# One core, a hybrid block: the state's part of the output mixing as one f32r product of stacked high and low parts

## The chip, the cores and the metric

The kernel runs on one core of a Trainium2 chip, in one launch. The metric is the device time of that core in microseconds, as the median of several executions. The host only lays data out.

## The reference, cut to what matters

The input x is 2 batches of 1024 tokens of 128 numbers. Four residual steps follow one another: a linear attention, a mixture-of-experts feed-forward, a gated recurrence, and the same feed-forward again.

```
x = x + attention(layernorm(x))
x = x + ffn(layernorm(x))
x = x + recurrence(layernorm(x))
x = x + ffn(layernorm(x))

recurrence(z):  combined = z @ W_in + b_in              # 128 + 8 columns
                gate = sigmoid(combined @ W_g + b_g)    # 8 columns
                state[t] = gate[t] * state[t-1] + (1 - gate[t]) * combined[t, 128:]
                out = concat(combined[:, :128], states) @ W_out + b_out
```

The change concerns the last line only: what the 8 states (with a ninth row of ones that carries the biases) add to `out`.

## The kernel before, in words

The 2048 tokens are cut into 4 blocks of 512 columns (`BLK`), each of 4 tiles of 128. The feed-forward is run 8 times (`FFN_BLOCKS`), 4 blocks for each of the two layers. One run is a loop over 25 units of 128 hidden columns (`UNITS`). For each unit TensorE makes a gate product and an up product (lines 1259 and 1267) and, three units later (`LAG`), the down product of the unit (line 1271). Each is `times`, lines 1196 to 1204: three f32r matmuls of 512 columns, high by high, high by low, low by high. Between the products ScalarE does the silu (line 618) and the high part of the hidden values (line 595, `hid_high`), VectorE the product with the up part (line 971) and the weighting by the expert's weight (line 952), and GpSimd the low part of the hidden values (line 444).

All else in a run is a *side*: a generator that yields the unit after which its next piece is due. `beside` (line 281) is called at the end of each unit, on every engine's own queue, and runs the due pieces of each side in the order of the list. In the loop over the feed-forward runs 2 to 5 (lines 1018 and 1313) the list on VectorE and on TensorE is first `route(p + 1)`, the routing of the next run, then `recur(p - 2)`, the recurrence of block m = p - 2. So there are four recurrences. Their stages are numbered by unit on line 58 and 59 (`M_...`): the gate product after unit 13, the tanh and the gates on ScalarE after 14 and 15, the input term and the scan on VectorE after 17 and 18 (lines 928 and 934), the mixing on TensorE after 21 (`M_MIX`, lines 1179 to 1185), the residual sum on VectorE after 22 (line 937). The last stage of the routing on VectorE, the three casts to bfloat16 and the two remainders between them (lines 896 to 904), is due after unit 20 (`R_RANK[9]`).

The mixing of block m is, for each of 4 tiles, an f32 product of the normalised input `zT` with the folded weights `w_mix`, and an f32 product of the states `stT` with `w_mix_s`, added in the same PSUM bank. `stT` holds the states in rows 0 to 7, ones in row 8, zeros in the rest. TensorE waits for the scan only:

```
pe.wait_ge(scan_step, SCAN_STEPS * (m + 1))
...
last = nc.tensor.matmul(ps[:, PS_A, cols], stT[:, cols], w_mix_s[:, :], start=False, stop=True)
```

The weights of the mixing are folded once, after unit 18 of run 1 (`fold`, lines 906 to 915 on VectorE). At the start TensorE runs matmuls on a constant tile `filler` while it has nothing else to do (`fill`, line 1035).

Of the kernel before, what the change touches and what calls it, by code (L numbers as in the profile page):

```python
# [5 lines left out]
P = 128  # L6
# [21 lines left out]
SMALL = GATE_AT + SD  # L28
KVW = D + HEADS
# [29 lines left out]
M_GATE, M_SIG, M_G, M_SCAN, M_MIX, M_X = 13, 14, 15, (17, 18), 21, 22  # L59
F_FOLD, F_OUT = 17, 18  # L60
# [4 lines left out]
def hybrid_kernel(nc, A, out):  # L65
# [4 lines left out]
    with ctx:  # L70
        def sb(name, shape, dt=f32):
            return ctx.enter_context(nc.sbuf_tensor(name, shape, dt))

        def sem(name):
            return ctx.enter_context(nc.semaphore(name))
# [68 lines left out]
        stT = sb("stT", [P, BLK])  # L144
# [27 lines left out]
        filler = sb("filler", [P, BLK], bf16)  # L172
# [27 lines left out]
        def bank(b):  # L200
            return ps[:, b, :]

# [53 lines left out]
        u_copied = sem("u_copied")  # L256

# [9 lines left out]
        LOGIT_STEPS, ROUTE_STEPS, CW_SPLITS, SCAN_STEPS, FOLDED, PADDED = 4, 35, 2 * PARTS - 1, 2, 5, 4  # L267
# [10 lines left out]
        def started(steps):  # L278
            return [steps, next(steps)]
# [95 lines left out]
        def _(pool):  # L375
# [8 lines left out]
            nc.gpsimd.memset(ln_eps[:, :], LN_EPS).then_inc(pool_const, 1)  # L384
            nc.gpsimd.memset(cw_parts[:, :, :], 0.0)
            nc.gpsimd.memset(stT[:, :], 0.0).then_inc(padded, 1)
            nc.gpsimd.memset(w_mix_s[:, :], 0.0).then_inc(padded, 1)
            nc.gpsimd.memset(w_small[:, :], 0.0).then_inc(padded, 1)
            nc.gpsimd.memset(carry[:, :], 0.0).then_inc(carry_ready, 1)
            pool.wait_ge(padded, 1)  # L390
            nc.gpsimd.memset(stT[0:SD + 1, :], 1.0).then_inc(padded, 1)
# [27 lines left out]
            def route(r, late=False):  # L419
                yield LATE_RSTD if late else R_POW  # L420
                rstd(route_ln, r)
            def recur(m):
                yield M_POW
                pool.wait_ge(rec_ln.mv_ready, BT * (m + 1))
                nc.gpsimd.tensor_tensor(rec_neg_mean[:, :], rec_ln.mv[:, 0, :, 0], neg_one[:, :], ALU.mult).then_inc(neg_mean_ready, 1)
                rstd(rec_ln, m)
                pool.wait_ge(neg_mean_ready, m + 1)
                pool.wait_ge(rec_ln.rstd_ready, m + 1)
                nc.gpsimd.tensor_tensor(rec_shift[:, :], rec_neg_mean[:, :], rec_ln.of(rec_ln.rstd, m), ALU.mult)\
                    .then_inc(shift_ready, 1)  # L430
                yield M_MIX
                pool.wait_ge(scan_step, SCAN_STEPS * (m + 1))
                nc.gpsimd.tensor_tensor(carry[:, 0:1], stT[0:SD, BLK - 1:BLK], keep[:, ds(m, 1)], ALU.mult).then_inc(carry_ready, 1)
# [35 lines left out]
            ffn(1, [started(route(2))])  # L469
# [7 lines left out]
        def _(act):  # L477
# [92 lines left out]
            def recur(m):  # L570
                yield M_Z
                act.wait_ge(shift_ready, m + 1)
                for t in range(BT):
                    if t == BT // 2:
                        yield M_Z + 1
                    nc.scalar.activation(z[:, t, :], xcur[:, t, :], ACT.Identity, bias=rec_shift[:, t:t + 1],
                                         scale=rec_ln.of(rec_ln.rstd, m)[:, t:t + 1]).then_inc(rec_ln.z_ready, 1)
                yield M_OUT
                act.wait_ge(zm_turned, m + 1)
                nc.scalar.activation(zT[:, :], bank(PS_A), ACT.Copy).then_inc(zmT_ready, 1)  # L580
                yield M_SIG
                act.wait_ge(gate_ps, m + 1)

                nc.scalar.activation(thT, ps[GATE_AT:SMALL, PS_A, :], ACT.Tanh,
                                     bias=b_half[GATE_AT:SMALL, 0:1], scale=0.5).then_inc(thT_ready, 1)
                yield M_G
                act.wait_ge(thT_ready, m + 1)
                nc.scalar.activation(omgT, thT, ACT.Copy, bias=0.5, scale=-0.5).then_inc(g_gate_ready, 1)
                nc.scalar.activation(gT, thT, ACT.Copy, bias=0.5, scale=0.5).then_inc(g_gate_ready, 1)

# [39 lines left out]
            nc.scalar.activation(ident_bf[:, :], ident[:, :], ACT.Copy).then_inc(ident_ready, 1)  # L630
            act.wait_ge(centred_ps, 1)
# [34 lines left out]
        def _(dve):  # L666
# [239 lines left out]
            def fold():  # L906
# [7 lines left out]
                dve.wait_ge(folded, FOLDED - 1)  # L914
                nc.vector.tensor_scalar(b_half[:, :], b_small[:, :], 0.5, None, ALU.mult).then_inc(folded, 1)

            def recur(m):
# [16 lines left out]
                nc.vector.tensor_tensor_scan(stT[0:SD, :], gT, inT, carry[:, 0:1], ALU.mult, ALU.add).then_inc(scan_step, 1)  # L934
                yield M_X
# [93 lines left out]
        def _(pe):  # L1029
# [5 lines left out]
            def fill(dst_bank, n):  # L1035
                for _ in range(n):
                    nc.tensor.matmul(bank(dst_bank), filler[:, 0:P], filler[:, :], start=True, stop=True)
# [129 lines left out]
            def recur(m):  # L1167
# [12 lines left out]
                pe.wait_ge(scan_step, SCAN_STEPS * (m + 1))  # L1180
                for t in range(BT):
                    cols = slice(t * P, (t + 1) * P)
                    nc.tensor.matmul(ps[:, PS_A, cols], zT[:, cols], w_mix[:, :], start=True, stop=False)  # L1183
                    last = nc.tensor.matmul(ps[:, PS_A, cols], stT[:, cols], w_mix_s[:, :], start=False, stop=True)  # L1184
# [224 lines left out]
```

## Time and profile before

| | |
|---|---|
| median of 3 runs | 503.54 us (503.31 to 505.41) |
| the profiled execution's own time | 505.38 us |
| its span in the profile | 503.6 us |
| PE busy | 488.9 us, 97% |
| DVE, ACT, POOL busy | 75%, 60%, 64% |
| granted TensorE clock, mean | 0.995 |

The span is the time between the first and the last instruction of the profile; the 1.8 us between it and the execution's own time lie outside. PE is TensorE, PEld its weight loads, DVE VectorE, ACT ScalarE, POOL GpSimd, SP SyncE. PEclk is the granted clock as a share of full speed, so 0.50 is 1.2 GHz and 1.00 is 2.4 GHz. A row of the timeline gives the start, the duration, the engine, the line, the operation, what it wrote from what, and, in brackets, how long the engine sat idle before it and what released it. Durations of matmuls include their drain, so the distance from one start to the next tells what one costs in a stream.

### The profile page before, as it was taken

To read this page: it belongs to the slowest core of one execution; us is meant where nothing else is said; L and a number is where in the kernel's file an instruction comes from. 1 tells how busy PE (TensorE), PEld (TensorE's weight loads), DVE (VectorE), ACT (ScalarE), POOL (GpSimd) and SP (SyncE) were. 2 spreads that over 40 slices of the span, in tenths; PEclk is the share of its full clock that TensorE was granted. 3 is DMA by queue.
4 is the path that set the end of the run, shared out by engine and by line. 5 is a ranking of instruction groups with operands and counts; after the bars stand their busy time and mean duration, and the time that the engine had idled before them with its cause. 6 is when DMAs were issued, how large, how long until landed. Compare 5 with 4: busy or idle time off the path is not lost.

```text
span 503.6 us, 8352 instructions
## 1 busy us (share of the span) xinstructions
PE 488.9 (97%) x2305; PEld 393.8 (78%) x2305; DVE 378.3 (75%) x975; ACT 304.4 (60%) x567; POOL 321.7 (64%) x311
## 2 busy tenths in 40 slices
PE   8898898999999999999999999999999999999996
PEld 4765676888888887888888887888888888888884
DVE  6687776867778777968888777968888779856664
ACT  4766845556545676457665677457765665565553
POOL 6788896766546675567555675567555665656663
PEclk9999998999999999999999999999999999999999
DMA  8440000000000000000000000000000000000000
GB/s 287 120 131 28 1 25 1 0 3 0 1 0 2 1 1 1 2 1 0 0 0 0 0 0 0 0 0 0 0 0 0 22 0 2 0 21 22 0 2 21
DMA packets 9135, 8.77 MB, mean 17 GB/s; under 512 B 1795, under 2 KB 6932, under 8 KB 9108
## 3 DMA queue, kind: packets, MB, share of 16 engines
q1 hardware_dynamic: 8436, 7.99, 5.3%
q10 hardware_dynamic: 672, 0.46, 0.3%
q8 instruction: 12, 0.20, 0.1%
q14 instruction: 15, 0.12, 0.1%
HBM read 7.40 MB, written 1.05 MB: 17 GB/s over the span
## 4 chain that ended last, share of the span: by engine, by line
PE 89%; DVE 3%; POOL 3%; ACT 2%; issue 2%; POOLq 0%; DVEq 0%; ACTq 0%
PE ps L1198 26%; PE ps L1204 25%; PE ps L1203 25%; PE ps L1032 2%; PE ps L1202 1%; PE ps L1200 1%; PE ps L1146 1%; POOL hid_lo L444 1%; PE ps L1115 1%; PE ps L1218 1%; PE ps L1063 1%; PE ps L1184 1%; PE ps L1183 1%; PE ps L1073 1%; PE ps L1099 1%
## 5 line engine op out<-in xcount | busy, mean ns | idle before, releaser
L444 POOL TENSOR_TENSOR hid_lo<-hid_sb,hid_hi 128x512 fp32r<-128x512 f32 x199 | 257.1, 1293 | 161.8 <-ACT hid_hi L595 161.5
L971 DVE TENSOR_TENSOR act_sb<-ps,silu_sb 128x512 f32<-128x512 f32 x164 | 112.7, 687 | 64.5 <-PE ps L1204 31.3
L618 ACT ACTIVATE silu_sb<-ps 128x512 f32<-128x512 f32 x175 | 104.0, 595 | 94.3 <-PE ps L1204 93.3
L595 ACT ACTIVATE hid_hi<-hid_sb 128x512 fp32r<-128x512 f32 x200 | 125.2, 628 | 47.2 <-DVE hid_sb L952 39.2
L952 DVE TENSOR_TENSOR hid_sb<-ps,act_sb 128x512 f32<-128x512 f32 x166 | 113.2, 683 | 6.0 <-PE ps L1218 1.9
L1198 PE MATMUL ps<-xh,gate_proj_hi 128*128 128x512 f32 (+1 forms) x200 | 86.1, 431 | 0.9 <-ACT silu_sb L602 0.9
L1198 PE MATMUL ps<-xh,up_proj_hi 128*128 128x512 f32 (+1 forms) x200 | 81.2, 406 | 0.0
L1198 PE MATMUL ps<-hid_hi,down_proj_hi 128*128 128x512 f32 x200 | 78.6, 393 | 0.2 <-POOL hid_lo L444 0.2
L1204 PE MATMUL ps<-xh,up_proj_lo 128*128 128x512 f32 (+1 forms) x200 | 78.3, 391 | 0.0
L1203 PE MATMUL ps<-xl,up_proj_hi 128*128 128x512 f32 (+1 forms) x200 | 78.1, 390 | 0.0
L1204 PE MATMUL ps<-xh,gate_proj_lo 128*128 128x512 f32 (+1 forms) x192 | 75.1, 391 | 0.0
L1203 PE MATMUL ps<-xl,gate_proj_hi 128*128 128x512 f32 (+1 forms) x192 | 74.9, 390 | 0.0
L1204 PE MATMUL ps<-hid_hi,down_proj_lo 128*128 128x512 f32 x177 | 69.0, 390 | 0.0
L1203 PE MATMUL ps<-hid_lo,down_proj_hi 128*128 128x512 f32 x177 | 68.9, 389 | 0.0
L1198 PEld LDWEIGHTS ps<-xh,gate_proj_hi 128*128 128x128 f32 x200 | 37.7, 189 | 8.7 <-issue 2.2
L1198 PEld LDWEIGHTS ps<-hid_hi,down_proj_hi 128*128 128x128 f32 x200 | 37.7, 188 | 8.5 <-POOL hid_lo L444 0.6
L1204 PEld LDWEIGHTS ps<-xh,up_proj_lo 128*128 128x128 f32 x200 | 37.7, 188 | 8.2
L1203 PEld LDWEIGHTS ps<-xl,up_proj_hi 128*128 128x128 f32 x200 | 37.7, 189 | 7.9
L1198 PEld LDWEIGHTS ps<-xh,up_proj_hi 128*128 128x128 f32 x200 | 37.7, 189 | 7.3
L1204 PEld LDWEIGHTS ps<-xh,gate_proj_lo 128*128 128x128 f32 x192 | 36.0, 188 | 7.8
L1203 PEld LDWEIGHTS ps<-xl,gate_proj_hi 128*128 128x128 f32 x192 | 36.3, 189 | 7.3 <-issue 1.0
L1204 PEld LDWEIGHTS ps<-hid_hi,down_proj_lo 128*128 128x128 f32 x177 | 33.2, 188 | 7.1
(213 smaller groups left out, 585.2 us busy)
## 6 DMA issues: line engine op xcount, KB each, us to landing
stage<-gate_proj_dram SPq DMA_DIRECT2D x5, 320.0 KB, 3.3
stage<-up_proj_dram SPq DMA_DIRECT2D x5, 320.0 KB, 3.5
stage<-down_proj_dram SPq DMA_DIRECT2D x5, 320.0 KB, 3.1
out_dram<-xcur SPq DMA_DIRECT2D x4, 256.0 KB, 2.3
x_tok<-x_dram SPq DMA_DIRECT2D x3, 256.0 KB, 6.6
sin_t<-sin_dram SPq DMA_DIRECT2D x2, 256.0 KB, 5.0
x_tok<-x_dram ACTq DMA_DIRECT2D x1, 256.0 KB, 4.4
cos_t<-cos_dram SPq DMA_DIRECT2D x2, 128.0 KB, 4.1
```

Of the source, the lines that this page charges most:

```text
L444: nc.gpsimd.tensor_tensor(hid_lo[:, u % HBUF, :], hid_sb[:, u % 2, :], hid_hi[:, u % HBUF, :].bitcast(f32), ALU.subtract).then_inc(lo_read ...
L595: nc.scalar.activation(hid_hi[:, u % HBUF, :], hid_sb[:, u % 2, :], ACT.Copy).then_inc(hi_ready, 1)
L618: nc.scalar.activation(silu_sb[:, u % 2, :], bank(PS_G[u % 2]), ACT.Silu).then_inc(silu_ready, 1)
L952: nc.vector.tensor_tensor(hid_sb[:, u % 2, :], bank(PS_C), first_act(u) if first else act_sb[:, u % 2, :], ALU.mult)\
L971: nc.vector.tensor_tensor(dst, bank(PS_U[u % 2]), silu_sb[:, u % 2, :], ALU.mult).then_inc(told, 1)
L1032: last = nc.tensor.transpose(ps[:, dst_bank, t * P:(t + 1) * P], src(t), ident[:, :])
L1063: nc.tensor.matmul(ps[:, qkv_bank(a, t), 0:3 * D], a_zT[a][:, t * P:(t + 1) * P], w_qkv[:, :], start=True, stop=True).then_inc(qkv_ready, 1)
L1073: last = nc.tensor.matmul(ps[:, dst, 0:KVW], qk_a[:, t, 1, :], v_a[:, t, :], start=(t == 0 and a != 1), stop=(t == BT - 1 and a != 0))
L1099: last = nc.tensor.matmul(ps[:, dst, t * HEADS:(t + 1) * HEADS], q_t(b, t), kv[:, b // 2, D:KVW], start=True, stop=True)
L1198: nc.tensor.matmul(dst, W_hi[w][:, cols], hi, start=start, stop=False)
L1203: nc.tensor.matmul(dst, W_hi[w][:, cols], lo, start=False, stop=False)
L1204: return nc.tensor.matmul(dst, W_lo[w][:, cols], hi, start=False, stop=stop)
```

## The change

The states and the weights are each split in an f32r high part and the low remainder. Four groups of 9 rows stand at partitions 0, 32, 64 and 96 (`STACK`): for the states high, low, high, low; for the weights high, high, low, low. One f32r matmul over all 128 rows then adds the four products. ScalarE writes the two high groups after unit 19, VectorE the two low groups after unit 20, and TensorE's mixing, still after unit 21, waits for both instead of for the scan. The states lie in the first half of the sine table. GpSimd sets their ones row after unit 2 of run 1; the zeros of the two stacked tiles are copied by ScalarE at the start. `filler` has 128 columns instead of 512, and `fill` issues four matmuls of 128 for each of 512.

```
-M_GATE, M_SIG, M_G, M_SCAN, M_MIX, M_X = 13, 14, 15, (17, 18), 21, 22
-F_FOLD, F_OUT = 17, 18
+M_GATE, M_SIG, M_G, M_SCAN, M_HIGH, M_LOW, M_MIX, M_X = 13, 14, 15, (17, 18), 19, 20, 21, 22
+F_CLEAR, F_FOLD, F_OUT = 2, 17, 18
...
-        stT = sb("stT", [P, BLK])
+        stT = sin_t[:, 0:BT].rearrange("p t a d -> p (t a d)")
+        st_parts = sb("st_parts", [P, BLK], f32r)
+        w_parts = sb("w_parts", [P, D], f32r)
...
-        filler = sb("filler", [P, BLK], bf16)
+        filler = sb("filler", [P, P], bf16)
...
+        def part(tile, n):
+
+            return tile[n * STACK:n * STACK + SD + 1, :]
...
+            nc.gpsimd.memset(w_mix_s[:, :], 0.0).then_inc(padded, 1)
             nc.gpsimd.memset(cw_parts[:, :, :], 0.0)
-            nc.gpsimd.memset(stT[:, :], 0.0).then_inc(padded, 1)
-            nc.gpsimd.memset(w_mix_s[:, :], 0.0).then_inc(padded, 1)
...
-            pool.wait_ge(padded, 1)
-            nc.gpsimd.memset(stT[0:SD + 1, :], 1.0).then_inc(padded, 1)
...
+            def ones_row():
+                yield F_CLEAR
+                pool.wait_ge(rot_mul, 2 * NBLK * BT)
+                nc.gpsimd.memset(stT[0:SD + 1, :], 1.0).then_inc(padded, 1)
...
+                yield M_HIGH
+                act.wait_ge(scan_step, SCAN_STEPS * (m + 1))
+                act.wait_ge(x_ready, NBLK + m)
+                for n in (0, 2):
+                    nc.scalar.activation(part(st_parts, n), stT[0:SD + 1, :], ACT.Copy).then_inc(st_high, 1)
...
+            act.wait_ge(padded, 1)
+            for t in range(BT):
+                nc.scalar.activation(st_parts[:, t * P:(t + 1) * P], w_mix_s[:, :], ACT.Copy).then_inc(parts_zero, 1)
+            nc.scalar.activation(w_parts[:, :], w_mix_s[:, :], ACT.Copy).then_inc(parts_zero, 1)
             act.wait_ge(centred_ps, 1)
...
-                dve.wait_ge(folded, FOLDED - 1)
+                dve.wait_ge(parts_zero, BT + 1)
+                dve.wait_ge(folded, 2)
+                for n in (0, 1):
+                    nc.vector.tensor_copy(part(w_parts, n), w_mix_s[0:SD + 1, :]).then_inc(folded, 1)
+                dve.wait_ge(folded, 6)
+                for n in (2, 3):
+                    nc.vector.tensor_tensor(part(w_parts, n), w_mix_s[0:SD + 1, :], part(w_parts, 0).bitcast(f32), ALU.subtract)\
+                        .then_inc(folded, 1)
...
+                yield M_LOW
+                dve.wait_ge(st_high, 2 * (m + 1))
+                for n in (1, 3):
+                    nc.vector.tensor_tensor(part(st_parts, n), stT[0:SD + 1, :], part(st_parts, 0).bitcast(f32), ALU.subtract)\
+                        .then_inc(st_low, 1)
                 yield M_X
...
-                for _ in range(n):
-                    nc.tensor.matmul(bank(dst_bank), filler[:, 0:P], filler[:, :], start=True, stop=True)
+                for m in range(n * BT):
+                    nc.tensor.matmul(ps[:, dst_bank, m % BT * P:(m % BT + 1) * P], filler[:, :], filler[:, :], start=True, stop=True)
...
-                pe.wait_ge(scan_step, SCAN_STEPS * (m + 1))
+                pe.wait_ge(st_high, 2 * (m + 1))
+                pe.wait_ge(st_low, 2 * (m + 1))
...
-                    last = nc.tensor.matmul(ps[:, PS_A, cols], stT[:, cols], w_mix_s[:, :], start=False, stop=True)
+                    last = nc.tensor.matmul(ps[:, PS_A, cols], st_parts[:, cols], w_parts[:, :], start=False, stop=True)
```

What the edits do to the queues shows at two places. The first is VectorE's queue around the end of unit 20 of a run in the loop. Before, in the order of the program (a line in the middle left out where it repeats):

```order
L952 TENSOR_TENSOR hid_sb<-ps,act_sb 128x512 [waits lo_ready,act_ready]
L957 REGISTER_ALU
L971 TENSOR_TENSOR act_sb<-ps,silu_sb 128x512 [waits hid_ready,u_ready,silu_ready]
L804 REGISTER_ALU
L899 CAST cw_parts<-ps 128x4x16 [waits route_step]
...
L899 CAST cw_parts<-ps 128x4x16 [waits cw_split]
L900 REGISTER_ALU
L950 REGISTER_ALU [waits cw_split]
L952 TENSOR_TENSOR hid_sb<-ps,act_sb 128x512 [waits lo_ready,act_ready]
```

And in the changed kernel, the same place (L983 is the old L952, L1002 the old L971, L918 the old L899):

```order
L983 TENSOR_TENSOR hid_sb<-ps,act_sb 128x512 [waits lo_ready,act_ready]
L988 REGISTER_ALU
L1002 TENSOR_TENSOR act_sb<-ps,silu_sb 128x512 [waits hid_ready,u_ready,silu_ready]
L823 REGISTER_ALU
L918 CAST cw_parts<-ps 128x4x16 [waits route_step]
...
L918 CAST cw_parts<-ps 128x4x16 [waits cw_split]
L919 REGISTER_ALU
L962 REGISTER_ALU [waits cw_split]
L964 TENSOR_TENSOR st_parts<-sin_t,st_parts 9x512 [waits st_high]
L964 TENSOR_TENSOR st_parts<-sin_t,st_parts 9x512
L981 REGISTER_ALU
L983 TENSOR_TENSOR hid_sb<-ps,act_sb 128x512 [waits lo_ready,act_ready]
```

The two subtractions stand behind the third cast and ahead of the next unit's weighting. The second place is TensorE's queue at the mixing, before:

```order
L1183 MATMUL ps<-w_mix,zT 128x128 [waits scan_step]
L1184 MATMUL ps<-w_mix_s,stT 128x128
L1183 MATMUL ps<-w_mix,zT 128x128
L1184 MATMUL ps<-w_mix_s,stT 128x128
```

and in the changed kernel:

```order
L1215 MATMUL ps<-w_mix,zT 128x128 [waits st_low,st_high]
L1216 MATMUL ps<-w_parts,st_parts 128x128
L1215 MATMUL ps<-w_mix,zT 128x128
L1216 MATMUL ps<-w_parts,st_parts 128x128
```

The order of the eight products is the same; the first of them now waits for the two subtractions and the two copies.

## Rows read from the trace of the kernel before

**Rows 1.** The page: busy time of each engine, and the granted clock in 40 slices.

```profile
PE 488.9 (97%) x2305; PEld 393.8 (78%) x2305; DVE 378.3 (75%) x975; ACT 304.4 (60%) x567; POOL 321.7 (64%) x311
...
PEclk9999998999999999999999999999999999999999
```

**Rows 2.** Busy time by stretch: stretch, length, then each engine's busy us, last PEclk, DMA.

```profile
160.00:440.00 280.00, 280.00 (x1321) 229.70 (x1320) 223.48 (x568) 176.73 (x326) 173.13 (x155) 1.00 0.00 1
```

**Rows 3.** Timeline of PE around the mixing of the second block (m = 1).

```profile
267.77 0.39 PE L1204 MATMUL ps<-hid_hi,down_proj_lo 128*128 128x512 f32 x1
268.00 0.38 PE L1183 MATMUL ps<-w_mix,zT 128*128 128x128 f32 x2
268.22 0.39 PE L1184 MATMUL ps<-w_mix_s,stT 128*128 128x128 f32 x2
...
269.70 0.48 PE L1198 MATMUL ps<-xh,gate_proj_hi 128*128 x1
```

**Rows 4.** Timeline of DVE in the same block, unit 20 and the start of 21.

```profile
266.08 0.69 DVE L952 TENSOR_TENSOR hid_sb<-ps,act_sb 128x512 f32<-128x512 f32 x1
266.69 0.68 DVE L971 TENSOR_TENSOR act_sb<-ps,silu_sb 128x512 f32<-128x512 f32 x1
267.29 0.21 DVE L899 CAST cw_parts<-ps 128x64 bf16<-128x64 f32 x1
...
268.33 0.22 DVE L899 CAST cw_parts<-ps 128x64 bf16<-128x64 f32 x1
268.74 0.69 DVE L952 TENSOR_TENSOR hid_sb<-ps,act_sb 128x512 f32<-128x512 f32 x1 [0.19 <-DVE cw_parts L899]
```

**Rows 5.** Timeline of ACT: the two gate copies (first block), the silu of unit 20 (second).

```profile
199.21 0.62 ACT L588 ACTIVATE rot<-rot_a 8x512 f32<-8x512 f32 x1
199.73 0.61 ACT L589 ACTIVATE rot_b<-rot_a 8x512 f32<-8x512 f32 x1
...
265.57 0.58 ACT L618 ACTIVATE silu_sb<-ps 128x512 f32<-128x512 f32 x1
```

**Rows 6.** DVE, prices near the subtraction: a group by line, and a row of the timeline.

```profile
L928 DVE SCALAR_TENSOR_TENSOR ps<-ps,b_small,rot 8x512 f32<-8x512 f32 x4 | 2.9, 737 | 0.0
...
497.09 0.69 DVE L1023 TENSOR_TENSOR hid_lo<-hid_sb,hid_hi 128x512 fp32r<-128x512 f32 x1 [0.70 <-ACT hid_hi L595]
```

**Rows 7.** Timeline of PE: four bf16 and four f32 transposes, each with what follows.

```profile
101.15 0.40 PE L1152 MATMUL ps<-ident_bf,cw_parts 128*128 128x128 bf16 x4
101.38 0.89 PE L1115 MATMUL ps<-w_o,zT 128*128 128x128 f32 x6
...
81.43 0.66 PE L1082 MATMUL ps<-ident,qk 128*128 128x128 f32 x4 [1.97 <-ACT qk L496]
81.84 0.48 PE L1198 MATMUL ps<-xh,gate_proj_hi 128*128 128x512 f32 x1
```

**Rows 8.** The stretch after that wait (PEclk third from the end), and another wait of PE.

```profile
82.50:85.90 3.40, 3.40 (x11) 2.74 (x10) 1.38 (x5) 1.34 (x3) 2.49 (x3) 0.50 0.00 0
...
59.47 0.66 PE L1082 MATMUL ps<-ident,qk 128*128 128x128 f32 x4 [1.72 <-ACT qk L496]
```

**Rows 9.** Timeline of the first block (m = 0): the mixing on PE, unit 21 on DVE.

```profile
211.17 0.38 PE L1183 MATMUL ps<-w_mix,zT 128*128 128x128 f32 x2
...
212.11 0.69 DVE L952 TENSOR_TENSOR hid_sb<-ps,act_sb 128x512 f32<-128x512 f32 x1 [0.19 <-POOL hid_lo L444]
```

**Rows 10.** Timeline of the start: the weight load of the first real product, ScalarE's next work.

```profile
4.04 0.71 PEld L1048 LDWEIGHTS ps<-w_qkv,centring 128*128 128x128 f32 x2 [0.33 <-DMA w_qkv<-w_qkv_dram]
...
5.94 0.49 ACT L632 ACTIVATE w_qkv<-ps 128x384 f32<-128x384 f32 x1 [2.46 <-PE ps L1048]
```

**Rows 11.** Timeline at the fold: a 9-row sum, unit 19's low part, its down product.

```profile
150.81 0.27 DVE L911 TENSOR_TENSOR w_mix_s<-ps,w_out_s 9x128 f32<-9x128 f32 x1
...
154.56 1.28 POOL L444 TENSOR_TENSOR hid_lo<-hid_sb,hid_hi 128x512 fp32r<-128x512 f32 x1 [0.45 <-ACT hid_hi L595]
...
157.52 0.39 PE L1198 MATMUL ps<-hid_hi,down_proj_hi 128*128 128x512 f32 x1
```

More of the change, by code:

```diff
@@ L28 @@
 SMALL = GATE_AT + SD
+STACK = 32
 KVW = D + HEADS
@@ L256, in hybrid_kernel @@
         u_copied = sem("u_copied")
+        parts_zero, st_high, st_low = sem("parts_zero"), sem("st_high"), sem("st_low")
         block = ctx.enter_context(nc.Block())
@@ L266, in hybrid_kernel @@
                  "b_in_s": b_in_s, "w_g": w_g, "w_g_s": w_g_s, "b_small_in": b_small_in, "w_out": w_out, "w_out_s": w_out_s, "keep": keep}
-        LOGIT_STEPS, ROUTE_STEPS, CW_SPLITS, SCAN_STEPS, FOLDED, PADDED = 4, 35, 2 * PARTS - 1, 2, 5, 4
+        LOGIT_STEPS, ROUTE_STEPS, CW_SPLITS, SCAN_STEPS, FOLDED, PADDED = 4, 35, 2 * PARTS - 1, 2, 9, 3
         FFN_BLOCKS = 2 * NBLK
@@ L468, in _ @@
             ffn(0, [started(route(1, late=True)), started(pieces(weight_lo, PIECE_LO_AT, SPLIT + 1)), started(attention(2)), started(attention(3))])
-            ffn(1, [started(route(2))])
+            ffn(1, [started(route(2)), started(ones_row())])
             with pool.Fori(2, LAST_REC + 1) as p:
```

## The prediction, made before the changed kernel ran

> **What bounds the kernel now.** I read the page first: PE is busy 97% of the span, at nearly full clock but for one slice [rows 1]. That is an average, so I next took the stretch in which all four recurrences lie. From 160 to 440 us PE is busy 280.00 of 280.00 us at a granted clock of 1.00 [rows 2]. TensorE waits for nobody there; DVE is busy 223.48 us, ACT 176.73, POOL 173.13. Two things follow. Work taken off PE in this stretch is time won. And any wait put on PE's queue is time lost in full, since its queue is strictly in order and has no idle time later in which to make it good. So the timeline at the mixing decides: when does PE come to it, and how far along are the engines it will now wait for?
>
> In block m = 1 PE starts the mixing at 268.00, straight behind the last down matmul of the unit [rows 3]. At that moment DVE is still in the side work of unit 20: the third cast starts at 268.33, and its next real work is at 268.74 [rows 4]. DVE runs about one unit behind PE here. Before the change this hurts nobody, since PE's mixing asks only for the scan, long done. The first block looks the same (PE 211.17, DVE 212.11) [rows 9], and the third and fourth repeat the second.
>
> **What the change takes off PE.** One f32 product of 128 columns costs 268.22 - 268.00 = 0.222 us from start to start, in two records; the eight of a mixing take 269.70 - 268.00 = 1.70 us [rows 3]. Four of the eight become f32r products. No f32r product of 128 columns is in this trace. Below, the bound is the bf16 transposes, (101.38 - 101.15)/4 = 0.058 us each; the nearest f32 operation with one weight load is the f32 transpose, (81.84 - 81.43)/4 = 0.103 us each [rows 7]; above, it costs what f32 costs, 0.222. I take 0.11, about the transpose, since its weights are as wide. That saves 4 x (0.222 - 0.11) = 0.45 us a block, 1.8 us for four blocks; the bounds are 0 and 4 x 4 x (0.222 - 0.058) = 2.6 us.
>
> The Trainium skill ("FP8 and Floating Point Precision", TensorE Precision Notes) says that true FP32 takes four passes of the array. One pass in place of four would bring the product to a quarter, an estimate of 0.056 us by that page, and the sum would win 2.7 us on PE in place of 1.8. The transpose row speaks for the smaller gain: an operation with a full f32 weight load did not come out below 0.10 us.
>
> **What it adds to the path.** ScalarE's two copies of 9x512 come after unit 19, ahead of the silu of unit 20. The gate copies of 8x512 stand 199.73 - 199.21 = 0.52 us apart, so two take 1.04 us. The scan ended long before, so nothing waits there. The silu of unit 20, which started at 265.57 and took 0.58 [rows 5], then starts at 266.61 and ends at 267.19. DVE's product of unit 20 needs it: it started at 266.69 [rows 4] and now starts at about 267.22, 0.53 us later. The casts keep their place behind it. Then come the two subtractions, behind the last cast as the order of the queue shows. They start where unit 21 started, 268.74 + 0.53 = 269.27. Their price: an 8x512 operation of DVE takes 0.737 us with PSUM, a subtraction of 128x512 from SBUF to f32r takes 0.69 [rows 6], so nine rows are no cheaper than 128, and from start to start it is 266.69 - 266.08 = 0.61 [rows 4]. Two end at 269.27 + 0.61 + 0.69 = 270.57. PE, which comes at 268.00, starts at about 270.6: a wait of 2.6 us. In the first block the same steps give 212.11 + 0.53 + 1.30 = 213.94, so 2.8 us against 211.17 [rows 9]. Sum of the four: 2.8 + 3 x 2.6 = 10.6 us. Bounds for one wait: 2.0 us if ScalarE's copies delay nothing (268.74 + 1.30 = 270.04), 3.0 us if each operation brings 0.1 us of its own waiting.
>
> Behind the subtractions on DVE are queued the weighting and product of unit 21, 1.8 us later than before; PE stands meanwhile, so nothing of theirs comes late: after the wait PE has the mixing, the gate product of unit 22 and a down product whose low part was made earlier.
>
> **What the wait does to the clock.** The trace has two instructive stretches. After 1.97 us of idle PE and four transposes [rows 7] the granted clock fell to 0.50 from 82.5 to 85.9; a wait of 1.72 us that ended at 59.47 [rows 8] was not followed by one, for the only slice of the page below 9 is the seventh, 75.5 to 88.1 us [rows 1]. 0.50 is the lower level, 1.2 GHz. While it holds, 3.4 us of PE time do 1.7 us of work, so one fall costs 1.7 us, in full, since PE is the bound. The new waits leave PE idle for 2.6 us less the last matmul's drain, some 2.4 us: longer than the one that was followed by a fall. But two waits of nearly the same length came out differently, so length alone doesn't decide. I take two falls in the four blocks, 3.4 us, and keep 0 and 6.8 us as bounds.
>
> **Costed at nothing.** *The start:* `filler` is written sooner, but the first real product waits for its weights' DMA until 4.04 and ran at 4.41, right behind the fill; 28 matmuls of 128 are as many columns as 7 of 512. I put it at 0, with 0.3 us either way. ScalarE's five copies fall in the 2.46 us in which it waited for the first product [rows 10]. GpSimd loses a memset at the start and gets it back after unit 2 of run 1, where it isn't waited for. *The fold:* four more operations of DVE with 9 rows, at most 0.27 us each [rows 11], delay unit 19 by about 1 us; its low part was ready at 154.56 + 1.28 = 155.84 and is used at 157.52 [rows 11], 1.7 us of cover. Without this cover the 1 us would be paid once. *The states' place:* the sine table is read for the last time in run 0.
>
> **The sum.** 10.6 - 1.8 + 3.4 = 12.2 us. The profiled execution took 505.38 us and would take 517.6. It stood 1.8 us above the median of the runs, though, so what I predict is the median: 503.54 + 12.2 = 515.7 us, 2.4% slower.
>
> **Rivals.**
> *The clock holds.* For it: the 1.72 us wait. Against: the new ones are longer than 1.97 us. Time: 503.54 + 8.8 = 512.3 us. Chance 0.20.
> *The clock falls at each mixing.* Time: 503.54 + 8.8 + 6.8 = 519.1 us. Chance 0.12.
> *The change doesn't do what it says:* the f32r product of 128 columns costs 0.222 us like the f32 one. For it: all f32r products in the trace have 512 columns, so nothing shows how narrow ones fare. Against: it has one weight load where f32 has two records. Time: 515.7 + 1.8 = 517.5 us. Chance 0.10.
> *PE doesn't wait, and the change wins.* If the subtractions were done when PE comes, only the saved 1.8 us would be left: 501.8 us. It needs DVE to finish them at 268.0, 2.6 us sooner than I work out. For it: DVE is idle for 56.5 us of the stretch of rows 2, so a short lag could be caught up. Against: the lag is there in all four blocks, the casts stand ahead of the subtractions, and even side by side with them PE would be late. Chance 0.04, a quarter of it for a win above 0.5%.
>
> **Chances and range.** The forecast (one to three falls, 514.0 to 517.4 us) has 0.54. Slower by over 0.5% (about what a measurement of this kernel can tell from no change) holds in every case but the last: 0.96. Within 0.5%: 0.03. Faster: 0.01. The range goes from 510.5 (no fall, a short wait, a cheap product) to 519.5 (four falls); waits of 3.0 us with falls, and the case without a wait, are left out.
>
> **What would show it.** PE's row of the first mixing product (L1215) should have an idle time of about 2.4 us before it, released by DVE's L964, in all four blocks. L964 should show eight instructions of about 0.69 us, the first of each pair behind a cast of L918. The f32r product's records should be half as many (16) and about 0.11 us apart from what follows. The clock should read 0.50 for 3.4 us after some of the mixings. It would be wrong if PE's idle time there were under 1 us, if the releaser were ACT's copies, or if a wait appeared elsewhere: at the down product of unit 19 or 20, or in the fold.

## The result and the profile after

The changed kernel took 520.39 us (median of 6 runs, 518.51 to 521.49), the kernel before 504.44 us beside it (503.31 to 505.41): 1.031 times as long, interval 1.029 to 1.033. Against the 503.54 us from which the prediction started that is 16.9 us more, where 12.2 were predicted (against the 504.44 us it is 16.0). The time lies 0.9 us above the upper end of the range. The profiled execution took 520.11 us and its span is 518.3.

The page of the changed kernel, busy time and granted clock in 40 slices, beside [rows 1]:

```profile
PE 492.0 (95%) x2330; PEld 398.3 (77%) x2346; DVE 385.2 (74%) x987; ACT 309.6 (60%) x580; POOL 320.7 (62%) x310
...
PEclk9999999999999999899998999999998999999999
```

PE is busy for a smaller share of a longer span. Three slices stand below 9, the 17th, 22nd and 31st (207 to 220, 272 to 285 and 389 to 402 us); a fourth fall of the clock, from 335 us on, lies across the border of two slices (336.9 us) and lowers neither below 9. The seventh slice, which was below 9 before, is not.

Busy time by stretch (stretch, length, then each engine's busy us, the granted clock, DMA), the first line beside [rows 2], the others behind the four mixings:

```profile
160.00:440.00 280.00, 268.51 (x1216) 218.81 (x1225) 214.54 (x537) 170.81 (x317) 161.80 (x147) 0.98 0.00 1
...
212.00:215.50 3.50, 3.50 (x16) 3.21 (x16) 1.61 (x3) 0.63 (x1) 1.27 (x1) 0.52 0.00 0
...
273.60:277.00 3.40, 3.40 (x13) 3.01 (x13) 1.15 (x2) 0.96 (x2) 1.27 (x1) 0.50 0.00 0
335.00:338.40 3.40, 3.40 (x13) 2.82 (x12) 0.88 (x2) 1.26 (x3) 1.27 (x1) 0.50 0.00 0
396.50:400.00 3.50, 3.50 (x11) 2.75 (x10) 1.05 (x2) 1.11 (x2) 1.81 (x2) 0.52 0.00 0
```

PE was busy for all of the 280 us before, and now stands for 11.5 of them. After every one of the four mixings the granted clock is 0.50, the lower level of 1.2 GHz, for about 3.4 us (the means of 0.52 are those of stretches 0.1 us longer). The waits of PE name the cause of the 11.5 us (engine, line, releaser: us in all, times, longest):

```profile
PE ps L1215 <- DVE st_parts L964: 11.5, 4, 2.9
```

Timeline of PE at the mixing of the second block, where [rows 3] are from:

```profile
269.63 0.39 PE L1236 MATMUL ps<-hid_hi,down_proj_lo 128*128 128x512 f32 x1
272.89 0.46 PE L1215 MATMUL ps<-w_mix,zT 128*128 128x128 f32 x2 [2.87 <-DVE st_parts L964]
273.11 0.30 PE L1216 MATMUL ps<-w_parts,st_parts 128*128 128x128 f32 x1
273.25 0.44 PE L1215 MATMUL ps<-w_mix,zT 128*128 128x128 f32 x2
```

The last down matmul started at 269.63, and before the change the next instruction followed such a one 0.23 us later (267.77 to 268.00 in [rows 3]). So PE was due at 269.86 and started at 272.89: 3.03 us. The 2.87 in the row leaves out the drain of the last matmul. The other three blocks give 3.04, 3.02 and 3.03, and the sum is 12.1 us.

Timelines of DVE and of ACT there, beside [rows 4] and [rows 5]:

```profile
269.34 0.69 DVE L1002 TENSOR_TENSOR act_sb<-ps,silu_sb 128x512 f32<-128x512 f32 x1 [0.71 <-PE ps L1236]
...
271.00 0.22 DVE L918 CAST cw_parts<-ps 128x64 bf16<-128x64 f32 x1
271.35 1.40 DVE L964 TENSOR_TENSOR st_parts<-sin_t,st_parts 9x512 fp32r<-9x512 f32 x2
272.77 0.69 DVE L983 TENSOR_TENSOR hid_sb<-ps,act_sb 128x512 f32<-128x512 f32 x1
```

```profile
266.88 0.63 ACT L610 ACTIVATE hid_hi<-hid_sb 128x512 fp32r<-128x512 f32 x1 [1.59 <-DVE hid_sb L983]
267.42 1.27 ACT L604 ACTIVATE st_parts<-sin_t 9x512 fp32r<-9x512 f32 x2
268.71 0.60 ACT L633 ACTIVATE silu_sb<-ps 128x512 f32<-128x512 f32 x1
```

Both engines do what the prediction said, in its order, only more slowly. The product of unit 20 started 268.00 - 266.69 = 1.31 us ahead of PE's arrival before, and 269.86 - 269.34 = 0.52 now, so it is 0.79 us later and not 0.53. (Its row names PE as the releaser, but the silu of unit 20 ended at 268.71 + 0.60 = 269.31, just ahead of it; in the experiment at partition 0 below, the row of the same product names the silu.) The subtractions start 1.49 us after PE's arrival, take 1.40 (not 1.30), and PE starts 0.14 us behind them.

### The ledger, block by block

PE's transposes mark the same points of both kernels: those of `qk` in the second run, of `cw_parts` behind the fold, and those of `yT` behind the first and the second mixing and at the end. Before, then after:

```profile
81.43 0.66 PE L1082 MATMUL ps<-ident,qk 128*128 128x128 f32 x4 [1.97 <-ACT qk L496]
...
158.20 0.40 PE L1152 MATMUL ps<-ident_bf,cw_parts 128*128 128x128 bf16 x4
...
223.50 0.60 PE L1032 MATMUL ps<-ident,yT 128*128 128x128 f32 x4
...
280.33 0.60 PE L1032 MATMUL ps<-ident,yT 128*128 128x128 f32 x4
...
499.48 0.66 PE L1032 MATMUL ps<-ident,yT 128*128 128x128 f32 x4 [0.69 <-ACT yT L564]
```

```profile
80.45 0.66 PE L1113 MATMUL ps<-ident,qk 128*128 128x128 f32 x4 [1.97 <-ACT qk L506]
...
155.74 0.40 PE L1183 MATMUL ps<-ident_bf,cw_parts 128*128 128x128 bf16 x4
...
225.35 0.60 PE L1063 MATMUL ps<-ident,yT 128*128 128x128 f32 x4
...
286.48 0.60 PE L1063 MATMUL ps<-ident,yT 128*128 128x128 f32 x4
...
514.18 0.66 PE L1063 MATMUL ps<-ident,yT 128*128 128x128 f32 x4 [0.69 <-ACT yT L574]
```

The changed kernel is 0.98 us ahead at 80 us, 2.46 us ahead at the fold, and 14.70 us behind at the end, so the four blocks cost 17.16 us, 4.3 us each. One block runs 286.48 - 225.35 = 61.13 us where it ran 56.83. Behind the last of them nothing is added: the transposes that follow it stand at 391.96 before and 406.65 after, 14.69 us apart.

The step from 0.98 to 2.46 is the fall of the clock from 82.5 to 85.9 us of [rows 8], which this execution of the changed kernel didn't have. Executions of the kernel before come in two groups about 2 us apart (503.3 and 505.4 us), and the profiled one, with this fall, is of the upper group. Therefore the spans differ by 14.7 us and the medians by more. Of the changed kernel the profile shows one execution; the six, from 518.51 to 521.49 us at mean granted clocks from 0.990 to 0.981, need not all have the same number of falls.

### The profile page after: what moved, and what is told of

It reads as the page before. It is cut to its first block, busy times and chain, and to the rows that moved or that the text cites. A ratio compares the mean times of both kernels' runs of the same rounds, so it can differ in the third digit from the quotient of the medians.

```text
span 518.3 us, 8459 instructions
## 1 busy us (share of the span) xinstructions
PE 492.0 (95%) x2330; PEld 398.3 (77%) x2346; DVE 385.2 (74%) x987; ACT 309.6 (60%) x580; POOL 320.7 (62%) x310
## 4 chain that ended last, share of the span: by engine, by line
PE 85%; DVE 5%; ACT 3%; issue 3%; POOL 2%; DMA 1%; another core or an unknown queue 0%; POOLq 0%; DVEq 0%; ACTq 0%
PE ps L1230 26%; PE ps L1236 24%; PE ps L1235 24%; PE ps L1063 2%; PE ps L1215 1%; PE ps L1177 1%; PE ps L1234 1%; PE ps L1232 1%; PE ps L1146 1%; DMA x_tok<-x_dram 1%; POOL hid_lo L454 1%; ACT silu_sb L617 1%; PE ps L1130 1%; PE ps L1209 1%; PE ps L1104 1%
## 5 line engine op out<-in xcount | busy, mean ns | idle before, releaser
L1002 DVE TENSOR_TENSOR act_sb<-ps,silu_sb 128x512 f32<-128x512 f32 x164 | 112.8, 688 | 74.4 <-PE ps L1236 43.9
L983 DVE TENSOR_TENSOR hid_sb<-ps,act_sb 128x512 f32<-128x512 f32 x166 | 113.4, 684 | 5.5 <-remote 1.9
L1230 PE MATMUL ps<-xh,gate_proj_hi 128*128 128x512 f32 (+1 forms) x200 | 87.2, 436 | 0.5 <-ACT silu_sb L617 0.5
L1235 PEld LDWEIGHTS ps<-hid_lo,down_proj_hi 128*128 128x128 f32 x177 | 33.4, 189 | 7.2
```

The lines of the kernel that those rows point to most:

```text
L983: nc.vector.tensor_tensor(hid_sb[:, u % 2, :], bank(PS_C), first_act(u) if first else act_sb[:, u % 2, :], ALU.mult)\
L1002: nc.vector.tensor_tensor(dst, bank(PS_U[u % 2]), silu_sb[:, u % 2, :], ALU.mult).then_inc(told, 1)
L1230: nc.tensor.matmul(dst, W_hi[w][:, cols], hi, start=start, stop=False)
L1235: nc.tensor.matmul(dst, W_hi[w][:, cols], lo, start=False, stop=False)
```

## The experiments

Three theories stood at the start. **Wait and clock:** PE waits for VectorE's subtractions, and the clock falls because of that wait. **Narrow products:** something in the f32r products of 128 columns slows the mixing or the clock. **Start:** part of the difference comes from the first microseconds. Edits are against the changed kernel, but for one.

### PE kept at work inside the wait

```
                 yield M_MIX
+                pe.wait_ge(scan_step, SCAN_STEPS * (m + 1))
+                fill(PS_A, 12)
                 pe.wait_ge(st_high, 2 * (m + 1))
```

> The changed kernel, where TensorE runs 48 matmuls of 128 columns on the constant tile (about 2.8 us at full clock) between the scan and the mixing, that is inside its wait. Theory W: the subtractions end when they did, so the mixing starts no sooner, but the clock doesn't fall; 4 x 1.7 = 6.8 us come back: 513 to 514 us. Rival P (the falls come from the narrow f32r products): the falls stay, 520 us. If bf16 fills do not hold the clock: 520 us too, then the chain of e1 decides.

514.24 us (1.019, 1.016 to 1.022). VectorE is as late as in the changed kernel, but the clock doesn't fall in any of the four blocks, and PE's wait shrinks to what the 48 matmuls of `filler` don't fill:

```profile
PE ps L1217 <- DVE st_parts L964: 0.7, 4, 0.2
```

The same marks stand at 225.28 and 284.78 here, so a block runs 59.50 us and not 61.13. One fall of the clock costs 1.63 us, four cost 6.5 us. The idle time, not the mixing, brings the clock down.

### The product in f32 again, with all the new waits

```
-                    last = nc.tensor.matmul(..., st_parts[:, cols], w_parts[:, :], start=False, stop=True)
+                    last = nc.tensor.matmul(..., stT[:, cols], w_mix_s[:, :], start=False, stop=True)
```

> The changed kernel with all its copies, subtractions and waits, but the states' part computed by the f32 product of the states and the padded weights, as before. Theory W: the waits and falls stay, and the 1.8 us of the f32r product are lost, in part at the lower clock: 522 to 523.5 us. Rival P: without the f32r products the falls go, 513 to 515 us, or, if they are dear, the kernel is faster than the changed one.

521.72 us (1.036, 1.033 to 1.039), 1.3 us more than the changed kernel and a little less than expected. PE waits the same 11.5 us and the clock falls after all four mixings. So the narrow f32r products bring a little, and have no part in the wait or in the falls. The second theory is gone.

### The start alone, in the kernel before

```
-        filler = sb("filler", [P, BLK], bf16)
+        filler = sb("filler", [P, P], bf16)
...
-                for _ in range(n):
-                    nc.tensor.matmul(bank(dst_bank), filler[:, 0:P], filler[:, :], start=True, stop=True)
+                for m in range(n * BT):
+                    nc.tensor.matmul(ps[:, dst_bank, m % BT * P:(m % BT + 1) * P], filler[:, :], filler[:, :], start=True, stop=True)
```

> The kernel before with the smaller constant tile and its matmuls of 128 columns alone; nothing of the recurrence is changed. If the start explains that the changed kernel comes to its loop about 1 us sooner, this is 0.6 to 1.0 us faster than before; if it was the fall of the clock in run 0 alone (missing in one profile, there in the other), it is within 0.3 us of before.

503.21 us (0.9989, 0.9972 to 1.0006): no difference. The gain of 0.6 to 1.0 us that I expected isn't there. The 0.98 us by which the changed kernel leads at 80 us isn't the smaller `filler`. A part of it is a shorter wait of PE for the first silu of the feed-forward, 0.51 us at 38.73 where the kernel before has 0.85 at 39.72; the rest, 0.6 us, is there by 17 us and comes and goes between executions. Which of the other edits shortens that wait wasn't tried.

### The mixing two units later, and one

```
-... M_HIGH, M_LOW, M_MIX, M_X = 13, 14, 15, (17, 18), 19, 20, 21, 22
+... M_HIGH, M_LOW, M_MIX, M_X = 13, 14, 15, (17, 18), 19, 20, 23, 24
```

> The changed kernel with the mixing due after unit 23 and the residual sum after 24, so two units (some 4.1 us of TensorE) later. Theory W (all of the loss is TensorE's wait of 3.03 us at the mixing, and the falls of the clock that follow each wait): no wait is left at the mixing, the granted clock stays at 1.00 in the loop, and the kernel is faster than before by the narrow products (0.44 us a block, 1.8 us) and by what the start gained (about 0.7 to 1 us): 501 to 502 us. Rival P (the f32r products themselves are dear or pull the clock down): the loss stays, 507 us or more. Rival L (a later mixing delays the next run's first pieces): a wait appears at the start of a run, over 1 us each, 505 us or more.

511.37 us (1.012, 1.010 to 1.015): far from the 501 to 502 that I expected. The wait at the mixing is gone, and so are the falls. But PE stands one product further on instead, twice in each block:

```profile
214.87 0.50 PE L1230 MATMUL ps<-xh,up_proj_hi 128*128 x1 [0.89 <-DVE act_sb L1002]
...
216.29 0.50 PE L1230 MATMUL ps<-hid_hi,down_proj_hi 128*128 128x512 f32 x1 [0.46 <-POOL hid_lo L454]
```

The prediction had said that nothing behind the subtractions comes late, and this expectation was built on it. That holds only while PE stands: during a wait of 3 us VectorE catches up. Without it VectorE is 0.79 + 1.4 = 2.2 us behind where it was, on top of its lag of a unit, and PE meets that at the next product that needs VectorE.

The theory that follows, **backlog**, says: the new side work makes VectorE about 2.2 us late, and PE pays it wherever it next depends on VectorE, less what PE has to do meanwhile. The mixing itself is 1.4 us of such work. So the mixing should be one unit later only, where most of the lag is over and the mixing still gives VectorE its 1.4 us:

```
+... M_HIGH, M_LOW, M_MIX, M_X = 13, 14, 15, (17, 18), 19, 20, 22, 23
```

> The changed kernel with the mixing due after unit 22 and the residual sum after 23, one unit (2.04 us) later. Theory B (the first late-mixing run showed it: the 2.2 us that VectorE spends more in unit 20 are a backlog; TensorE meets it at whichever of its waits comes first, and work that it has to do meanwhile shortens the loss): in that run's trace the subtractions end 0.6 us after TensorE has done unit 22 and the turn of the routing, and the mixing's 1.34 us then cover what unit 23 waited for. So one wait of about 0.6 us a block, no fall of the clock: 4 x (0.6 - 0.44) - 0.4 = 0 to 1 us above before, 503.5 to 505 us, and faster than with the mixing two units later (511.4). Theory W' (only the distance from the subtractions to the mixing counts, later is better): slower than 511.4 us.

505.23 us (1.002, 1.000 to 1.004), 15 us under the changed kernel, with the mixing and the residual sum moved by one unit. It isn't faster than the kernel before. The timeline of its second mixing:

```profile
270.83 0.46 PE L1215 MATMUL ps<-w_mix,zT 128*128 128x128 f32 x2 [0.43 <-DVE st_parts L964]
...
272.20 0.45 PE L1230 MATMUL ps<-xh,gate_proj_hi 128*128 x1
```

There is one short wait, no other in the block, and no fall of the clock in the four blocks. The mixing takes 272.20 - 270.83 = 1.37 us where it took 1.70 [rows 3].

### One subtraction instead of two

```
-                for n in (1, 3):
+                for n in (1,):
...
-                pe.wait_ge(st_low, 2 * (m + 1))
+                pe.wait_ge(st_low, m + 1)
```

> The changed kernel without the fourth group of the states (low part by low part is left out of the sum), so VectorE makes one subtraction instead of two. Theory B: TensorE's wait goes from 3.03 to about 2.33 us a block. If each still has its fall of the clock: 520.4 - 2.8 = 517.6 us. If waits of 2.3 us are not followed by falls: 511 us; between, by 1.7 us for each fall that goes.

514.72 us (1.020, 1.017 to 1.024). PE comes at 210.01 + 0.23 = 210.24 and starts at 212.56:

```profile
210.01 0.39 PE L1236 MATMUL ps<-hid_hi,down_proj_lo 128*128 128x512 f32 x1
212.56 0.46 PE L1215 MATMUL ps<-w_mix,zT 128*128 128x128 f32 x2 [2.16 <-DVE st_parts L964]
```

The wait is 2.32 us, 0.71 less than 3.03: each subtraction is paid in full, one behind the other. And in this profile the clock fell after two of the four mixings only, the first and the third.

### The subtractions ahead of the routing's casts

```
-                ffn(p, [started(route(p + 1, (p + 1) % NBLK)), started(recur(p - 2))])
+                ffn(p, [started(recur(p - 2)), started(route(p + 1, (p + 1) % NBLK))])
```

> The changed kernel with the recurrence ahead of the routing in VectorE's list, so that the subtractions come before the five operations of the casts in unit 20. Theory B: the wait at the mixing is 3.03 - 1.45 = 1.6 us; the casts come later than before but are used a unit later. With no falls, 503.5 - 0.4 + 4 x (1.6 - 0.44) = 507.7 us; with a fall at each, 514.5 us. A wait of 1.72 us in run 0 was not followed by a fall, so the first is likelier. Rival (the casts' late end moves the wait to the routing's turn in unit 22): over 1 us of wait at the turn.

517.19 us (1.026, 1.022 to 1.030), where 507.7, or 514.5 with all falls, was expected. The clock fell after three of the four mixings. The expectation missed: without the five operations of the casting ahead of them the subtractions should have been done 1.4 us sooner, and the idle time of PE fell from 2.87 to 2.57 us only. Timelines of POOL and DVE in the second block:

```profile
269.54 1.26 POOL L454 TENSOR_TENSOR hid_lo<-hid_sb,hid_hi 128x512 fp32r<-128x512 f32 x1 [1.03 <-ACT hid_hi L610]
269.69 2.36 DVE L964 TENSOR_TENSOR st_parts<-sin_t,st_parts 9x512 fp32r<-9x512 f32 x2
```

PE came at 269.25 + 0.23 = 269.48. The pair starts 0.21 us behind that, where it stood 1.49 us behind in the changed kernel, and takes 2.36 us in place of 1.40: 1.28 us won and 0.96 lost. The line's instructions run from 684 to 1648 ns: the first of each pair takes 1.65 us, the second 0.68. In all four blocks the first started while GpSimd's low part was running, as here, 0.15 us into it.

### The pieces spread over more units

```
+... M_HIGH, M_LOW, M_MIX, M_X = 13, 14, 15, (17, 18), 21, 22, 24, 24
```

> The changed kernel with the copies after unit 21, the subtractions after 22, the mixing and the residual sum after 24: the added work lies in units in which VectorE has little of the routing left. Theory B: no wait of over 0.3 us a block, no fall: before minus 1.8 us for the narrow products and 0.4 for the start, 501.3 to 502.5 us. Rival L (mixing at the run's end delays the next run's start): a wait in units 0 to 3 of the next run, 504 us or more.

510.75 us (1.011, 1.009 to 1.014), again a miss. The pair meets GpSimd's low part once more, and PE waits at the mixing (0.39 us) and at the next run's first unit, the place that rival L had named:

```profile
215.21 1.29 POOL L454 TENSOR_TENSOR hid_lo<-hid_sb,hid_hi 128x512 fp32r<-128x512 f32 x1 [1.02 <-ACT hid_hi L610]
...
215.37 2.39 DVE L964 TENSOR_TENSOR st_parts<-sin_t,st_parts 9x512 fp32r<-9x512 f32 x2
217.79 0.69 DVE L983 TENSOR_TENSOR hid_sb<-ps,act_sb 128x512 f32<-128x512 f32 x1
...
218.51 0.63 ACT L610 ACTIVATE hid_hi<-hid_sb 128x512 fp32r<-128x512 f32 x1 [2.89 <-DVE hid_sb L983]
...
220.30 0.49 PE L1230 MATMUL ps<-xh,gate_proj_hi 128*128 x1 [0.87 <-ACT silu_sb L633]
```

The silu that PE waits for stood on ScalarE behind the high part, which started only at 218.51, when VectorE's weighting from 217.79, itself behind the subtractions, was done. So this wait too comes from VectorE's lateness, and not from the late place of the mixing.

### The second copy and the second subtraction at partition 0

```
-                for n in (0, 2):
+                for dst in (part(st_parts, 0), z[0:SD + 1, :, :].rearrange("p t d -> p (t d)").bitcast(f32r)):
...
-                for n in (1, 3):
+                for dst in (part(st_parts, 1), yT[0:SD + 1, :].bitcast(f32r)):
```

> This kernel has the change, but ScalarE's second copy and VectorE's second subtraction write tiles at partition 0 (places that are not read at that moment) and not the third and fourth group of the stack, so two of the four partial products are missing from the sum. Question: are two operations of 9x512 that write other partitions than they read further apart than those that write the same ones? Theory (the shift itself costs): the pair of copies takes about 1.1 us (0.52 from start to start) and not 1.27, the pair of subtractions 1.30 (0.61 from start to start) or less and not 1.40. Rival (the distance has another cause, such as both reading one tile, and does not depend on the partitions): 1.27 and 1.40 as before, and TensorE waits 3.0 us a block as before.

519.37 us, a single execution; this kernel leaves out two of the four partial products. The timeline of ACT in the first block, the two copies between the operations around them:

```profile
207.87 0.63 ACT L610 ACTIVATE hid_hi<-hid_sb 128x512 fp32r<-128x512 f32 x1 [1.60 <-DVE hid_sb L983]
208.40 0.62 ACT L604 ACTIVATE st_parts<-sin_t 9x512 fp32r<-9x512 f32 x1
208.92 0.61 ACT L604 ACTIVATE z<-sin_t 9x512 fp32r<-9x512 f32 x1
209.44 0.57 ACT L633 ACTIVATE silu_sb<-ps 128x512 f32<-128x512 f32 x1
```

Start to start it is 0.52 us twice, where the changed kernel has 0.64 and 0.65 (206.28, 206.92 and 207.57 in its first block). On DVE:

```profile
210.05 0.69 DVE L1002 TENSOR_TENSOR act_sb<-ps,silu_sb 128x512 f32<-128x512 f32 x1 [0.43 <-ACT silu_sb L633]
...
212.05 0.68 DVE L964 TENSOR_TENSOR st_parts<-sin_t,st_parts 9x512 fp32r<-9x512 f32 x1
212.76 0.68 DVE L964 TENSOR_TENSOR yT<-sin_t,st_parts 9x512 fp32r<-9x512 f32 x1
213.37 0.67 DVE L983 TENSOR_TENSOR hid_sb<-ps,act_sb 128x512 f32<-128x512 f32 x1
```

The first subtraction, which still writes partitions 32 to 40, is followed after 0.71 us, the second, at partition 0, after 0.61 (212.05, 212.76, 213.37). The pair therefore still takes 1.39 us, and not the 1.30 of the expectation: the edit moved the second of the two only. So the operation at other partitions starts only when the one ahead has ended, and the next one waits for its end too; others overlap by 0.1 us. That is the 1.29 in place of 1.04 us on ScalarE and the 1.40 in place of 1.30 on VectorE. What about the partitions does it stays open: each such operation here both writes other partitions than it reads and begins its output at another partition than the operation ahead did, and the operation behind it goes back to partition 0. No run parts the two. PE's idle time is 2.59 us here, and the clock fell after three of the four mixings.

### One subtraction, and the mixing one unit later

> This kernel has the change with two edits: the low part of the state goes into the stack once and not twice (only the first subtraction is left, so the product low times low is missing from the sum of the mixing), and the mixing stands one unit later (M_MIX, M_X = 22, 23). Theory (VectorE's backlog is the whole cost, and a wait that long is what the clock falls on): one subtraction less brings VectorE to its work about 0.7 us sooner than in e2_mix_late1, where TensorE still waited 0.58 us a block; the wait is gone (under 0.1 us a block), no fall of the clock in the loop, and the narrow products' 1.8 us are left over. Median about 502.0 us, 0.2 to 0.5% under the kernel before. Rival (late mixing costs something of its own, such as a later product of unit 23): TensorE waits 0.3 us or more a block at another place, and the time is 503.5 or more.

This kernel leaves the product of low part by low part out of the sum. 502.52 us (0.9965, 0.9947 to 0.9983): it is the only one whose interval lies below the kernel before, by some 1.8 us, which is less than the 0.5% that the prediction set as the bound of a difference. PE waits nowhere from 84 us to the last run, and the granted clock is 1.00 throughout. A block runs 277.32 - 220.79 = 56.53 us, 0.30 less than before, and that is what the narrow products are worth: 1.2 us for four. The lower group of its executions lies at 501.7 us and that of before at 503.2; the other 0.35 us is the shorter wait at 39 us, which this kernel has as well.

## Why the prediction missed its range

**What bounds the kernel, where PE would wait, and for whom** came as predicted: PE idle at L1215, released by L964, in all four blocks, with the subtractions behind the last cast and the silu of unit 20 behind ScalarE's copies. The direction was right, and the rival in which PE doesn't wait is excluded. So are the ones in which the clock holds or the f32r product costs what f32 costs (one of f32r leaves one record in the trace, one of f32 two). The case that came was the one given 0.12, "the clock falls at each mixing", at 519.1 us, and it came with longer waits.

Three terms of the sum were mis-sized, against 12.2 us predicted and 16.9 measured:

- *The number of falls*: two were taken, four came, at 1.63 us each: 6.5 us and not 3.4, and this is the largest error, 3.1 us. The price of one fall (1.7) was right. The two rows from which I judged, 1.97 us of idle time with a fall and 1.72 without, gave no reason for just half of the falls. Part of this error comes from the next one: the falls were forecast for an idle time of 2.4 us, and it was 2.87. The experiments have two falls of four at 2.16 us, six of eight at 2.57 and 2.59, and all at 2.87 (below).
- *The length of the wait*: 12.1 us and not 10.6. The delay of unit 20's product is 0.79 and not 0.53 us, since the two copies take 1.29 us until the next operation starts and not 1.04; the pair of subtractions takes 1.40 and not 1.30; and PE needs another 0.14 us, which the sum left out. The first two have one cause, the output at other partitions: at partition 0 the distance shrank for both copies and for the one subtraction that was moved. My upper bound, 0.1 us for each operation, gave 3.0 us and was the true value; the range left this out together with the falls, and that closed it 0.9 us too low. (The lower end has no sum behind it either: by the bounds named, four waits of 2.0 us, no fall and 2.6 us of gain, it would be 508.9 and not 510.5.)
- *The gain of the narrow products*: 0.30 us a block, 1.2 us in all and not 1.8. In the fourth block of the changed kernel an f32r product is followed after 0.14 us (395.35 to 395.49) and not after 0.11, and the f32 one after it takes 0.19 and not 0.22:

```profile
395.13 0.46 PE L1215 MATMUL ps<-w_mix,zT 128*128 128x128 f32 x2 [2.87 <-DVE st_parts L964]
395.35 0.31 PE L1216 MATMUL ps<-w_parts,st_parts 128*128 128x128 f32 x1
395.49 0.43 PE L1215 MATMUL ps<-w_mix,zT 128*128 128x128 f32 x2
395.68 0.30 PE L1216 MATMUL ps<-w_parts,st_parts 128*128 128x128 f32 x1
```

  The estimate of 0.056 us by the page of the Trainium skill ("FP8 and Floating Point Precision", TensorE Precision Notes) is not borne out at this width, where an f32r product takes 0.14 us. What bounds it wasn't tested; its weight load takes 0.19 us in the trace, as that of the f32 products, and that of the bf16 transposes 0.10.

The terms as measured, 12.1 + 6.5 - 1.2 = 17.4 us, are 0.2 us from the 17.16 of the ledger. Costed at nothing were the fold, rightly: the marks of before and after are 2.46 us apart on either side of it (101.15 in [rows 7] and 98.69 after, then 158.20 and 155.74), and the start, where 0.35 us is gained. 17.16 less 0.35 is 16.8 us, and 520.39 is 16.9 above 503.54.

**"Nothing of theirs comes late"** was right for the changed kernel, and only there. Two expectations built on it failed, for kernels without the wait: VectorE's lateness had been hidden by the very wait that it caused.

## What to carry to other kernels

A wait that is put on a saturated in-order engine costs its length, and on TensorE the clock on top: 1.6 us a time here, for waits of 3 us. When side work is added to an engine that runs one unit behind, look for the place where the bound engine next needs it, and move the consumer, not only the producer; but the delay is a debt, and taking one wait away shows it at the next. Here one unit (2 us) was the best place tried, and two cost 6 us more. But even there the whole change only came out even (505.23 us, 1.000 to 1.004 times the kernel before): its gain of 1.2 us on PE was used up by waits of 0.4 us and more a block. Before a piece is moved ahead on VectorE, look at what GpSimd is doing at the new place.

## What the runs showed of the hardware

**Idle time of PE and the clock.** The first line is of two profiles, the last of three, the others of one each; PE's idle time is that of the row of the wait, at the mixing or, for the mixing later by 2 and spread, at the products behind VectorE:

```
idle time of PE   kernel                          falls after the four mixings
2.87 us           the change; f32 product         4; 4
2.59              copies at partition 0           3
2.57              subtractions ahead of casts     3
2.16              one subtraction                 2
0.4 to 0.9        mixing later by 1, 2; spread    0
```

The longer the idle time at this place, the more of the waits were followed by 3.4 us at 1.2 GHz. But the length isn't all. The wait ahead of the `qk` transposes of the second run is 1.97 to 2.02 us long in the profiles of all twelve kernels, and a fall follows it in eight, more often than the waits of 2.16 us. It has none in the changed kernel, with the product in f32, with the subtractions ahead of the casts, and with one subtraction and the mixing later by one. In these four the wait ended at 80.27 to 80.45 us, in the other eight at 80.50 to 81.43. So the moment of a wait seems to count beside its length; no run varied it alone.

**VectorE beside GpSimd.** A subtraction with both operands in SBUF that started while a GpSimd subtraction was running took 1.65 to 1.68 us and not 0.68, in each of the eight cases of two kernels; none of the other subtractions of this line took over 0.69 in any kernel. A VectorE operation with one operand in PSUM isn't slowed: in the changed kernel L983, from `ps` and `act_sb`, took its 0.69 us from 267.94 on, in the middle of GpSimd's low part (267.59, 1.29 us). There the subtractions missed GpSimd's next one by luck: it ended at 269.91 + 1.26 = 271.17, and they started at 271.35. The Trainium skill ("SBUF — State Buffer", Who interferes with whom) says that a VectorE instruction with two inputs in SBUF and a GpSimd instruction that reads SBUF share a port pair, that this pair is an exclusive lock, and that the order of issue decides which of the two is held up. If the subtraction does its work only after GpSimd's has ended, it would end at 269.54 + 1.26 + 0.68 = 271.48; it ended at 269.69 + 1.65 = 271.34, so the trace agrees with the rule to 0.14 us. No run took GpSimd's operation away, so the cause is read from the overlap and isn't isolated.

**Shifted partitions.** An operation of 9x512 that reads from partition 0 and writes from partition 32, 64 or 96, among operations that write from partition 0, costs 0.12 us more on ScalarE and 0.10 on VectorE from start to start: it overlaps neither neighbour (0.64 and 0.65 us against 0.52, and 0.71 against 0.61). Whether the shift between its input and its output does it, or the change of the output's first partition from one operation to the next, isn't shown.
